# Packed weight tiles and folded bias sums in a two-layer cross-attention kernel

**Trace summary.** The page is one execution under the profiler, slowest core; times in us unless marked ns, Lnnn a source line. Parts: engine busy times, 40 slices in busy tenths (PEclk is TensorE's granted clock), DMA queues, the critical chain, the costliest instruction groups (busy, mean ns, idle before and its releaser), DMA issues.

```text
span 240.8 us, 3425 instructions; the slowest of 8 cores (226.5 to 240.8 us)
## 1 busy us (share of the span) xinstructions
PE 225.2 (94%) x1184; PEld 187.5 (78%) x1184; DVE 170.1 (71%) x419; ACT 90.9 (38%) x202; POOL 117.7 (49%) x131
## 2 busy tenths in 40 slices
PE   6957995999999999999999999999999999997994
PEld 6743583459876577898998999899899989876962
DVE  0076975477999978968787867858783677574663
ACT  2021404236534551264541545453146344343340
POOL 1006779651599990338933427760460920563400
PEclk9997987588888888888888888888888899999999
DMA  6999989989350020020050020220000121000013
GB/s 154 205 290 326 184 138 141 216 235 377 142 174 0 0 87 1 3 87 3 0 162 12 3 87 0 91 62 25 0 3 1 44 90 44 0 4 0 0 44 131
DMA packets 16640, 21.47 MB, mean 89 GB/s; under 512 B 1008, under 2 KB 10480, under 8 KB 16624
## 3 DMA queue, kind: packets, MB, share of 16 engines
q1 hardware_dynamic: 16624, 21.27, 32.5%
HBM read 19.17 MB, written 2.10 MB: 88 GB/s over the span
## 4 chain that ended last, share of the span: by engine, by line
PE 76%; DMA 9%; SPq 8%; DVE 3%; ACT 1%; issue 1%; DVEq 0%; POOL 0%
PE bank L337 44%; PE bank L414 11%; DMA t_Wo<-Wo_v 9%; PE bank L386 9%; PE bank L358 9%; SPq L247 2%; SPq L251 2%; PE bank L443 1%; PE bank L458 1%; SPq L288 1%; SPq L290 1%; SPq L265 1%; SPq L269 1%; ACT t_probs L711 1%; DVE t_exp_bias L915 1%
## 5 line engine op out<-in xcount | busy, mean ns | idle before, releaser
L414 PE MATMUL bank<-t_Wo,t_WvT 128*128 128x512 f32 x48 | 28.5, 749 | 7.8 <-DMA t_Wo<-Wo_a 4.5
L414 PEld LDWEIGHTS bank<-t_Wo,t_WvT 128*128 128x128 f32 x48 | 11.0, 239 | 21.3 <-issue 16.5
L414 PE MATMUL bank<-t_WkT,t_WqT 128*128 128x256 f32 x96 | 25.8, 434 | 1.2 <-DMA t_WqT<-WqT_a 1.2
L414 PEld LDWEIGHTS bank<-t_WkT,t_WqT 128*128 128x128 f32 x96 | 21.1, 221 | 6.6 <-DMA t_WqT<-WqT_a 1.5
L337 PE MATMUL bank<-t_Wfc,t_oT 128*128 128x512 f32 x96 | 25.0, 417 | 1.2 <-ACT t_oT L677 1.2
L337 PEld LDWEIGHTS bank<-t_Wfc,t_oT 128*128 128x128 f32 x96 | 19.1, 203 | 5.5 <-ACT t_oT L677 1.8
L1314 POOL TENSOR_TENSOR t_y<-t_y,t_bias 128x512 f32<-128x512 f32 x6 | 7.5, 1279 | 18.1 <-DVE t_shift L933 18.1
L1288 POOL TENSOR_TENSOR t_rows_a<-t_a_hat,t_rows_a 128x512 fp32r<-128x512 f32 x4 | 5.2, 1293 | 22.4 <-ACT t_rows_a L705 22.4
L1341 POOL TENSOR_TENSOR t_row_part<-t_row_part,t_row_term 128x512 f32<-128x512 f32 x10 | 13.4, 1342 | 4.2 <-ACT t_row_term L730 3.5
L337 PE MATMUL bank<-t_xT,t_M_a 128*128 128x256 f32 x96 | 14.3, 312 | 0.0
L386 PE MATMUL bank<-t_Wvo_a,t_cT_a 128*128 128x512 f32 x48 | 14.0, 433 | 0.0
(11 more groups left out here) (219 smaller groups left out, 540.0 us busy)
## 6 DMA issues: line engine op xcount, KB each, us to landing
t_ctx_in<-ctx SPq DMA_DIRECT2D x8, 256.0 KB, 3.7
t_x_in<-x SPq DMA_DIRECT2D x4, 512.0 KB, 3.8
out<-t_y SPq DMA_DIRECT2D x6, 256.0 KB, 2.0
t_WqT<-WqT_a SPq DMA_DIRECT2D x4, 256.0 KB, 7.3
t_Wo<-Wo_a SPq DMA_DIRECT2D x1, 1024.0 KB, 13.0
t_fside_in<-fside SPq DMA_DIRECT2D x4, 256.0 KB, 6.7
t_WqT<-WqT_v SPq DMA_DIRECT2D x1, 1024.0 KB, 13.3
t_Wo<-Wo_v SPq DMA_DIRECT2D x1, 1024.0 KB, 22.3
```

The costliest lines, as they stand in the source:

```text
L414: mm = pe.matmul(out, left(e), right(e), start=e == 0, stop=e == NE - 1)
```

**Old kernel.**

| | before |
|---|---|
| time, median of 3 runs | 233.54 us (233.18 to 248.76) |
| span of the profiled execution, slowest core (3) | 240.8 us |
| span of the profiled execution, cores 4 to 7 | 226.5 to 228.4 us |
| granted TensorE clock, cores 0 to 3 / 4 to 7 (median) | 0.853 / 0.966 |
| PE, VectorE, ScalarE, GpSimd busy, core 6 | 90%, 75%, 39%, 52% |
| moved by DMA | 21.47 MB in 16,640 packets, 10,480 of them under 2 KB |

**Task.**

```python
def _cma(x1, x2, ln1_g, ln1_b, ln2_g, ln2_b, Wq, bq, Wk, bk, Wv, bv, Wo, bo):
    x1n = _ln(x1, ln1_g, ln1_b)
    x2n = _ln(x2, ln2_g, ln2_b)
    q, k, v = x1n @ Wq + bq, x2n @ Wk + bk, x2n @ Wv + bv
    attn = softmax(einsum('bqe,bke->bqk', q, k) * e ** (-0.5), axis=-1)
    return einsum('bqk,bke->bqe', attn, v) @ Wo + bo

# layer 0: x (32,256,512), ctx_512 and fside (32,256,256), weights 512x512 and 256x512
output = _cma(x, ctx_512, ...a) + _cma(x, fside, ...v) + x
x = _ln(output, ln_g, ln_b) @ fc_W + fc_b + output
# layer 1
Q, K, V = x @ Wq + bq, ctx_512 @ Wk + bk, ctx_512 @ Wv + bv
out = x + softmax(Q @ K.T * 512 ** -0.5) @ V @ Wo + bo
```

**Change tried.** The host packs each attention's WqT, WkT and key bias side by side (and WvT with Wo), with the chunks of one partition next to each other, so that a load is one long line per partition. The first weights come by chunk, and the folds of a work chunk by chunk. Rows are no longer spread over the partitions by DMA: one key row is spread by a matmul, gains become columns, and output biases are added to one row of what a matmul with ones sums. Sums with the normalisations' shifts are taken from M and Wvo in PSUM instead of from the raw weights.

```diff
-VECTORS += [("1_bq", 512), ("1_bk", 512), ("1_bv", 512), ("ln_g", 512), ("ln_b", 512)]
-ROWS = [("a_b1", 512), ("a_b2", 256), ("a_g1", 512), ("v_b1", 512), ("v_b2", 256), ("v_g1", 512),
-        ("a_bo", 512), ("v_bo", 512), ("fc_b", 512), ("1_bo", 512)]
+VECTORS += [("1_bq", 512), ("1_bv", 512), ("ln_g", 512), ("ln_b", 512)]
+ROWS = (("attn", 0, 2), ("fc", 32, 1), ("1", 64, 1))
+KEY_WIDTH = 256 + 1
+QK_WIDTH, VO_WIDTH = 512 + KEY_WIDTH, 256 + 512
...
-        G_bank, H_bank = [[A0, A1], [A0, A1], [F0, F1]], [[A2, F0], [A2, F0], [F2, F0]]
+        PIECES = {("qk", "a"): [(0, 1), (1, 2), (2, 3), (3, 4)]}
+        def pieces(w, k):
+            return PIECES.get((w, k), [(0, 2), (2, 4)])
+        G_bank, H_bank = [[A0, A1, A2, F0], [A0, A1, A2, F0], [F0, F1]], [[F1, F2], [F1, F2], [F2, F0]]
...
 # SyncE
-            load_weights(0, "a", ("WkT",), "qk_weights_a")
-            for j, sem_name in enumerate(("qk_weights_a", "Wq1_loaded", "Wq2_loaded", "Wq3_loaded")):
-                part = slice(j * P, (j + 1) * P)
-                sp.dma_start(raw[0]["WqT"][:, :, part],
-                             weights["a"]["WqT"].rearrange("(c p) n -> p c n", p=P)[:, :, part]).then_inc(s[sem_name], 16)
+            load_weights("qk", 0, "a", (0,))
+            sp.dma_start(key_row[:, :, :], key_rows).then_inc(s["key_row_loaded"], 16)
             sp.dma_start(cols[:, :], vectors).then_inc(s["columns_loaded"], 16)
-            load_rows("a")
-            load_weights(0, "a", ("WvT", "Wo"), "vo_weights_a")
+            load_weights("qk", 0, "a", (1, 2, 3))
+            load_weights("vo", 0, "a", (0, 1))
+            load_weights("qk", 1, "v", (0, 1))
             load_batch(0)
-            load_weights(1, "v", ("WkT", "WqT"), "qk_weights_v")
-            load_rows("v")
-            load_weights(1, "v", ("WvT", "Wo"), "vo_weights_v")
-            load_gain("a")
-            load_gain("v")
-            for target, name in ((bias_attn, "a_bo"), (row["v_bo"], "v_bo"), (bias_1, "1_bo"), (bias_fc, "fc_b")):
-                spread_row(target, name, "biases_loaded")
+            load_weights("vo", 1, "v", (0, 1))
+            for name, at, count in ROWS:
+                sp.dma_start(bias_rows[at:at + count, :], rows[name]).then_inc(s["bias_rows_loaded"], 16)
...
 # TensorE
+            def spread_key_row():
+                pe.wait_ge(s["key_row_loaded"], 16)
+                for j, bank in enumerate((N0, N1)):
+                    pe.matmul(bank[:, 0:KEY_WIDTH], ones[0:1, :], key_row[0:1, j, :],
+                              start=True, stop=True).then_inc(s["b2_spread"], 1)
+            def fold_M(n, k):
+                for first, end in pieces("qk", k):
+                    loaded(pe, "qk", k, range(first, end))
+                    for j in range(ND):
+                        mm = fold(G_bank[n][j][:, 0:KEY_WIDTH], lambda e: WqT(n, e)[:, j * P:(j + 1) * P],
+                                  lambda e: WkT(n, e, KEY_WIDTH), range(first, end))
+                mm.then_inc(s["G_done"], 1)
...
-            fold_M(0, "a", 0)
-            fold_M(0, "a", 1)
-            fold_O(0, "a", 0)
-            fold_O(0, "a", 1)
+            spread_key_row()
+            fold_M(0, "a")
+            fold_O(0, "a", 0, (0, 1))
+            fold_O(0, "a", 1, (0, 1))
+            fold_O(0, "a", 0, (2, 3))
+            fold_O(0, "a", 1, (2, 3))
             pe.wait_ge(s["M_split"], 1)
-            fold_M(1, "v", 0)
-            fold_M(1, "v", 1)
-            fold_u(0, "a")
-            fold_m(0, "a")
+            pe.wait_ge(s["m_step"], SUM_STEPS)
+            fold_M(1, "v")
+            pe.wait_ge(s["b2_ready"], 2)
             turn_x(0)
             pe.wait_ge(s["O_split"], 1)
+            pe.wait_ge(s["row_step"], ROW_KEYS[0][-1])
             fold_O(1, "v", 0)
             fold_O(1, "v", 1)
             turn_keys(0)
+            pe.wait_ge(s["M_split"], 2)
+            fold_m(0, "a")
+            fold_m(1, "v")
+            fold_u(0)
...
 # VectorE
+            def take_M(n, k):
...
+                for j in range(ND):
+                    dve.wait_ge(s["M_high"], ND * n + j + 1)
+                    u_last = dve.tensor_tensor_reduce(u_terms[:, j, :], G_bank[n][j][:, 0:KEY_WIDTH], b2[k][:, :], 1.0, 0.0,
+                                                      ALU.mult, ALU.add, u_column[k][:, j:j + 1])
+                    split = dve.scalar_tensor_tensor(out=M[k][:, LO, j, :], in0=G_of(n, j), scalar=column(k + "_g1", j),
+                                                     in1=M[k][:, HI, j, :], op0=ALU.mult, op1=ALU.subtract)
...
+                    dve.scalar_tensor_tensor(out=m_part[k][:, :], in0=G_of(n, j), scalar=column(k + "_b1", j),
+                                             in1=m_part[k][:, :] if j > 0 else m_raw[:, 0:C],
+                                             op0=ALU.mult, op1=ALU.add).then_inc(s["m_step"], 1)
...
+            def add_key_rows(n, k):
+                dve.wait_ge(s["O_high"], n + 1)
+                for j in range(NC):
+                    step = ROW_KEYS[n][j]
+                    dve.wait_ge(s["row_step"], step - 1)
+                    dve.scalar_tensor_tensor(out=row_part[:, :], in0=H_bank[n][j][:, :], scalar=column(k + "_b2", j),
+                                             in1=row_part[:, :], op0=ALU.mult, op1=ALU.add).then_inc(s["row_step"], 1)
...
-            bias_keys_and_queries(0, "a")
-            bias_values(0, "a")
-            sum_u(0, "a")
-            split_M(0, "a")
+            take_M(0, "a")
+            multiply_biases(0, "a")
+            add_key_rows(0, "a")
+            split_O(0, "a")
             take_moments_of_keys(0)
             take_moments_of_queries(0)
             finish_moments(0)
-            split_O(0, "a")
-            bias_keys_and_queries(1, "v")
-            bias_values(1, "v")
-            copy_u(0, "a")
-            copy_m(0, "a")
-            split_M(1, "v")
+            take_M(1, "v")
             low_x(0)
...
 # GpSimd
+            def spread_u(n, k):
+                pool.wait_ge(s["u_column_ready"], n + 1)
...
+                for j in range(ND):
+                    ins = pool.tensor_scalar(u_part[:, j * P:(j + 1) * P], ident[:, :], u_column[k][:, j:j + 1],
+                                             column(k + "_g1", j), ALU.mult, ALU.mult)
+                ins.then_inc(s["u_step"], 1)
...
 # host
-        own = {"WqT": Wq.T, "WkT": Wk.T, "WvT": Wv.T, "Wo": Wo}
-        weights[k] = {n: dram(f"{n}_{k}", w) for n, w in own.items()}
+        own = {"qk": np.concatenate([Wq.T, Wk.T, named[k + "_bk"][:, None]], axis=1),
+               "vo": np.concatenate([Wv.T, Wo], axis=1)}
+        weights[k] = {n: dram(f"{n}_{k}", w.reshape(-1, P, w.shape[1]).transpose(1, 0, 2)) for n, w in own.items()}
```

More of the change, by code:

```diff
@@ L21, with build_kernel @@
 VECTORS = [(f"{k}_{name}", width) for k in ("a", "v")
-           for name, width in (("g1", 512), ("g2", 256), ("bq", 512), ("bk", 512), ("bv", 512))]
-VECTORS += [("1_bq", 512), ("1_bk", 512), ("1_bv", 512), ("ln_g", 512), ("ln_b", 512)]
-ROWS = [("a_b1", 512), ("a_b2", 256), ("a_g1", 512), ("v_b1", 512), ("v_b2", 256), ("v_g1", 512),
-        ("a_bo", 512), ("v_bo", 512), ("fc_b", 512), ("1_bo", 512)]
-def build_kernel(nc, x, ctx, ctxT, fside, vectors, rows, weights, fc_W, out):
+           for name, width in (("g1", 512), ("b1", 512), ("g2", 256), ("b2", 256), ("bq", 512), ("bv", 512))]
+VECTORS += [("1_bq", 512), ("1_bv", 512), ("ln_g", 512), ("ln_b", 512)]
+ROWS = (("attn", 0, 2), ("fc", 32, 1), ("1", 64, 1))
+KEY_WIDTH = 256 + 1
+QK_WIDTH, VO_WIDTH = 512 + KEY_WIDTH, 256 + 512
+def build_kernel(nc, x, ctx, ctxT, fside, vectors, key_rows, rows, weights, fc_W, out):
     B, L, D = x.shape
     K, C = ctx.shape[1:]
-    E = weights["a"]["Wo"].shape[0]
+    E = weights["a"]["qk"].shape[1] * P
     NT, NK, ND, NC, NE = L // P, K // P, D // P, C // P, E // P
@@ L81, in build_kernel @@
         cols = sb("cols", [P, n_columns])
-        kb, vb, qb = ({k: sb(f"{n}_{k}", [P, NE]) for k in ("a", "v")} for n in ("kb", "vb", "qb"))
+        u_column = {k: sb(f"u_column_{k}", [P, ND]) for k in ("a", "v")}
         qk = {k: sb(f"qk_{k}", [P, 1]) for k in ATT}
+        qk_first = {k: sb(f"qk_first_{k}", [P, 1]) for k in ("a", "v")}
         qk_terms = sb("qk_terms", [P, NE])
         with ExitStack() as folding:
-            def raw_weights(j):
-                return dict(WqT=sb(f"WqT{j}", [P, NE, D], on=folding), Wo=sb(f"Wo{j}", [P, NE, D], on=folding),
-                            WkT=sb(f"WkT{j}", [P, NE, C], on=folding), WvT=sb(f"WvT{j}", [P, NE, C], on=folding))
             raw_fc = sb("raw_fc", [P, ND, D], on=folding)
@@ L96, in build_kernel @@
             u_part = sb("u_part", [P, D], on=folding)
[L97 to L101, removed]
+            m_raw, m_term = (sb(n, [P, KEY_WIDTH], on=folding) for n in ("m_raw", "m_term"))
+            bias_rows = sb("bias_rows", [P, D], on=folding)
+            raw_qk, raw_vo = [None, None], [None, None]
```

(220 more changed lines are left out.)

136 lines of the change are left out of this document (65 added, 71 removed).

**After the run.** Slower: a run takes 4.2% more time than it did.

The changed kernel took 243.43 us beside 235.02 us for the kernel before on the same chip (medians of four executions each). Ratios, and the ranges given with them, leave out executions in which the cores of one die ran at a lower clock than the other's, so they are not the quotients of such medians. What is left of the changed kernel took 242.49 to 243.92 us, and the ratio is 1.0422, with a 95% interval of 1.0338 to 1.0507. It is slower.

What follows compares the result with a forecast made beforehand. Loads, and what a late load holds back, were taken to bound the first 85 us, and a nearly always busy TensorE the untouched rest. The sum was 233.5 - 15 + 1 = 219.5 us, between 212 and 228.

Steps and rivals of the forecast that it cites:

- The new sums: VectorE's key, query and value sums go, but sums over the folded matrices replace them and come later: 1 us lost.
- The loads: In the first 85 us, early loads at 280 to 299 GB/s bring 85.45 to about 70: 15 us gained.
- The clock: Denser TensorE work is granted less clock, as on the die at 0.853 that took 239 us; part of 240 us.
- The way to the other side: Sums needing folded matrices in PSUM make in-order VectorE hold banks and normalisation back, with less clock: 240 us, chance 0.05.

**Why the prediction was wrong.**

The main cause of the outcome: two of the new bias sums stand in the wrong places of GpSimd's program. They belong to attention v, and are the raw sum from which its vector m starts and the spreading of its row u. Moving these two calls, and nothing else, takes the changed kernel from a ratio of 1.042 to one of 0.981 to the kernel before.

The forecast was a sum: 233.5 us, less 15 for loads that end earlier, plus 1 for new sums that come later. Both terms were mis-sized, and the second one turned the sign.

- **The new sums, sized at 1 us.** The old sums on VectorE go, and I set 1 us for the new ones without a row that gives it. VectorE's busy time did fall (170 us before, 160 after), but busy time was the wrong measure. Against the same kernel with the packing alone, the half of the change that takes the spread rows out and puts the new sums in costs (1.0422 - 0.9717) x 233.5 = 16.5 us; the two moves give (1.0422 - 0.9813) x 233.5 = 14.2 of it back. Before, TensorE's two projections stood 0.4 us apart and waited for neither sum. After, TensorE waits 5.89 us for u of v between them, and VectorE stands 11.94 us for m of v before it takes the folded matrix M_v. GpSimd does one behind the normalisation of the first batch and the other behind the splitting of its rows of keys, which itself waits for the first projection. With the sum of v moved ahead of the normalisation the ratio was 1.021, with u moved alone 1.010, with both 0.981.
- **The loads, sized at 15 us.** I expected the second batch's fside near 46 us, and it came at 45.96 (issued at 38.66, 7.3 us to landing); I expected the second fold of weights 9 to 10 us earlier, and it came 8.3 earlier. With the packing alone, all sums left as they were, the kernel took 0.9717 of the time before: 6.6 us of 233.5, not 15. In that run the first projection came at 45.48 us, 5.9 us earlier than before, and the matmuls that stood at 85.45 came at 80.89, 4.6 us earlier. I had the projection 10 us earlier and the stretch from there to those matmuls at 28 us instead of 34, without a row for the shorter stretch; it took 35.4. What holds them there is no load: in the chain of waits GpSimd adds the attention's bias row to the first x, then sums the shifts of attention 1 until 72.55, and TensorE stands 3.46 us for the last of these. In the kernel before these sums ended at 76.18, only 1.82 us ahead of the moments that the late fside held back (GpSimd, core 6):

```profile
71.57 4.61 POOL L1341 TENSOR_TENSOR t_row_part<-t_row_part,t_row_term 128x512 f32<-128x512 f32 x3
...
78.00 1.78 POOL L1260 TENSOR_TENSOR t_rstd<-t_var,t_power 128x6 f32<-128x6 f32 x1 [1.82 <-DVE t_var L969]
```

  I had read the wait for fside as the end of the path; right beside it ran a second chain on GpSimd. That run still spreads the rows by DMA, and VectorE stands 14.09 us for one of them at its start, so what the loads would give with the rows gone and the sums in time is not shown; 4.4 us (0.981) is what the whole change gives with both calls moved.
- **The clock.** I feared that denser work on TensorE would be granted less clock. It was the reverse. TensorE stood 3.72 us ahead of the turning of the keys, and the clock then read 0.50 from 52 to 58 us; it was back at 1.00 from 60 to 64, and after the wait of 5.89 us it read 0.50 again from 66 to 70. These are its two levels, 1.2 and 2.4 GHz. With both calls moved it read 1.00 from 50 to 70 us. Of the first two projections, in every run, one behind such a gap took 4.53 to 5.61 us and one without a gap 2.99 to 3.32. From the turning of the keys to the end of v's projection the changed kernel needs 22.1 us and the one with both moves 10.1 us. Of these 12 us, 5.7 are the wait for u, and 6.3 are the same matmuls running slower, so about half of that stretch's price is clock. How much the clock would cost if the waits stayed is open: idle matmuls that filled parts of two gaps did not bring it back (ratio 1.045).
- **The way to the other side.** I named 240 us, with VectorE, in order, holding back banks and the normalisation, and gave a slower kernel a chance of 0.05. The kind was right, and a part happened as said: VectorE takes the moments behind the key rows, so TensorE stands 6.95 us for x_hat, a gap that stays at 6.77 us with both calls moved. The larger part lay on another engine: VectorE itself waited 11.94 us at a stretch for GpSimd.

On TensorE's page in the Trainium skill, "TensorE: Matmul & The Clock Gate", the table at its head calls the queues of ScalarE, VectorE and GpSimd strict first-in first-out. The trace agrees: GpSimd idles 6.36 us for the moments with the sum of v, whose inputs were there, next in line; moved ahead, the same sum fills that time.

What stays open is the remaining point between both moves (0.981) and the packing alone (0.972), whose intervals overlap. With both moves the first projection starts at 51.22 us, 5.7 us later than with the packing alone, and the gap of 6.77 us ahead of x_hat stands before it; no run moved the moments ahead of the key rows in VectorE's program.

**What to carry to other kernels.**

When a change moves work from one source to another, list for each new result who waits for it and what stands ahead of it in its engine's program, before counting busy time: here 1.7 us of work on GpSimd (u of v) stood behind a wait of 11.2 us. Close gaps ahead of TensorE first: here they were paid for twice, as idle time and as slower matmuls after it. And look for the chain that ends just ahead of the one you shorten: here sums on GpSimd ended 1.82 us before what the late load held back.

**What the runs showed of the hardware.**

The loads of long lines ran at 297 to 325 GB/s on the core shown, and at 234 to 351 on the others, while all eight were loading; the first slices before had 117 to 161 GB/s. The page "DMA: Bandwidth & Descriptors" of the Trainium skill, section Specifications, gives about 358 GB/s from HBM as the limit per core. The slices of the changed kernel stay under it; in the kernel before one slice of 6.0 us on core 3 moved 377 GB/s, so in a single slice the figure is not a hard bound. Whether the short lines or the spread rows kept the early rate down was not separated by a run of its own, but the rows are the likelier cause: with the packing alone and the rows still spread, the second slice moved 145 GB/s and the seventh and eighth, in which five of the ten spread rows land, 155 and 154. TensorE's granted clock stood at 0.50 of full speed after it had waited 3.72 and 5.89 us, and at 1.00 over the same stage when these two waits were gone.
